# Group norm and pattern attention over NHWC tokens on one core: fifteen chunks held in SBUF over a change of batch instead of ten

## Chip, core and metric

The kernel runs on one core of a Trainium2 chip. The metric is the device time of one execution in microseconds. Three runs of the kernel before gave 2384.95, 2385.03 and 2385.36 us; the median is 2385.03 us.

## The reference, cut to what matters

```python
def _gn(v, G=32, eps=1e-5):          # per batch and group of 4 channels, over all tokens
    m = mean(v over H, W, 4 channels); s = var(v over the same)
    return (v - m) / sqrt(s + eps)

pat_k  = pattern @ Wk.T + bk                        # 128 x 128
qry    = _gn(x) @ Wq.T + bq                         # per token
weight = softmax(pat_k @ qry / sqrt(128))           # over 128 patterns
out    = x + weight @ pattern
```

`x` is 8 x 200 x 288 x 128 in float32: 8 batches of 57,600 tokens of 128 channels, 236 MB read at least once and 236 MB written. The statistics of a batch need all its tokens before its first token can be worked on.

## The kernel before, in words

**Tiling.** A batch is 50 chunks of 1152 tokens (128 partitions x 9 tokens, 590 KB). A chunk is 3 groups, a group is 3 tiles of 128 tokens. One group is one step of the main loops, so a batch has 150 steps and the kernel 1200. Group norm is folded into the weights: per batch the scaled matrix `M_sb` and the bias `bias_sb` (nine VectorE, four GpSimd and three TensorE pieces from step 133 to 149 of the batch before).

**A step.** TensorE (L678 to L686) turns the group's tokens by three transposes (`turn_x`, L629), makes the logits of the group before (L649), turns the shifted logits of the group three back (L658) and mixes the patterns of the group four back (L665). VectorE finds each row's smallest negated logit (`smallest`, L500), subtracts (`shift`, L509) and takes the reciprocal of the softmax sum of three groups back (L516). ScalarE copies the turned tokens out of PSUM (L386), shifts one tile (L400), scales (L393), takes the exponential (L406) and issues the store of a finished chunk. GpSimd adds the result to the tokens in place (L371).

**Chunks read in blocks.** For 14 chunks of each batch (`TURNED`, L38; in the first batch only those from chunk 16 on; in the last batch another list, 29 chunks) the tokens are read from DRAM a second time in 32 x 32 blocks (`read_blocks`, L311: four DMAs of 144 KB, in runs of 128 bytes) into one of three buffers `raw_sb`. VectorE then finishes the transpose with one instruction a group (`turn_blocks`, L525), which first waits for the read. Such a group needs no `turn_x` and no copy by ScalarE. The place of these VectorE instructions is written out by hand: step 3w - 7 + 2i for group i of chunk w (`turn_step`, L215). SyncE issues the read nine chunks ahead (`READ_LEAD`).

**Statistics of the next batch.** `bn_stats` runs over slabs: 10 slabs a batch of 5 chunks each, in 5 slab buffers. Slabs 2p and 2p+1 are pair p; a pair takes 32 instructions (L449), which `stats_due` (L527) spreads over the steps from `STATS_FROM[p]` to `STATS_FROM[p+1]`: 0, 30, 60, 85, 110, 134, counting a block transpose as one more item. In a step one of them goes ahead of `shift` if no block transpose is there; the others go at the end of the step.

**Held chunks and the order of SyncE.** The last slabs of a batch stay in SBUF when its statistics are done and are the first chunks worked on: `HELD_FROM` = 8, so slabs 8 and 9, ten chunks. The other 40 (`AGAIN`) are loaded a second time into a ring of 8 chunks, `x_sb` (`load_again`, L261). SyncE walks over the chunks in one queue: at chunk a it waits until a's result is stored, refills its place (`refill`: a slab piece of the next batch if a was a held chunk, else the ring's chunk eight ahead), issues one more slab piece if a is from 7 to 46 (`load_ahead`, L251: slabs 5 to 9 of the next batch, then 0 to 2 of the one after), and issues the four block reads if chunk a + 9 is read in blocks. In the first batch, the ten held chunks are turned before the loop starts.

Of the kernel before, what the change touches and what calls it, by code (L numbers as in the profile page):

```python
# [12 lines left out]
GROUP_CHUNK = 3  # L13
CHUNK_T = TILES * GROUP_CHUNK
SLAB_CHUNKS = 5
SLABS = 10
SLAB_BUFS = 5
PAIRS = SLABS // 2
HELD_FROM = 8
CHUNKS = SLABS * SLAB_CHUNKS  # L20
HELD = (SLABS - HELD_FROM) * SLAB_CHUNKS
AGAIN = CHUNKS - HELD
XBUFS = 8
# [11 lines left out]
RAWS, LAST_RAWS = 3, 6  # L35
READ_LEAD = 9

TURNED = (2, 6, 8, 10, 12, 14, 16, 20, 25, 29, 33, 38, 42, 46)  # L38

LAST_TURNED = (0, 2, 4)  # L40
LAST_GROUPS = len(LAST_TURNED) * GROUP_CHUNK
BLOCKS_FROM = 16


TURNED_AHEAD = HELD * GROUP_CHUNK
STATS_FROM_FIRST = (0, 33, 58, 83, 109, 134)
RING_READ_LEAD = 3
HIGHEST = 3.0e38

# [4 lines left out]
STORE_LAG = 7  # L54
STORES = HELD + XBUFS

STATS_FROM = (0, 30, 60, 85, 110, 134)
AHEAD_FROM, AHEAD_FROM_FIRST = 7, 7
SUM_AT, MEAN_AT, SQUARES_AT, MOMENTS_AT, SCALE_AT = 137, 139, 142, 144, 147
POOL_VARIANCES_AT, POOL_SQUARES_AT, POOL_RSTD_AT = 133, 136, 141  # L60
NORM_PE, NORM_DVE, NORM_POOL = 3, 9, 4
# [2 lines left out]
def program(nc, x, pattern, Wq, bq, Wk, bk, out):  # L64
    B, H, W_, C = x.shape
# [1 line left out]
    assert C == P and K == P  # L67
    tokens = H * W_
    assert tokens == P * CHUNKS * CHUNK_T
    assert SLABS == 2 * SLAB_BUFS and XBUFS + RAWS >= HELD  # L70
    CW = C // NG
    W1 = C + 1
    inv_sqrt_d = float(C) ** -0.5
# [9 lines left out]
    with ExitStack() as ctx:  # L83
# [84 lines left out]
        def wait_group(eng, done, g):  # L168
            if g >= 0:
                eng.wait_ge(done, g + 1)  # L170

        def input_chunk(a):

            return AGAIN + a if a < HELD else a - HELD

        def chunk_place(b, a):
            if a < HELD:
                return slab[:, (HELD_FROM + a // SLAB_CHUNKS) % SLAB_BUFS, a % SLAB_CHUNKS, :]
            return x_sb[:, (b * AGAIN + a - HELD) % XBUFS, :]
# [6 lines left out]
        def in_blocks(w):  # L186

            b, a = divmod(w, CHUNKS)
            return w >= BLOCKS_FROM and (a % 5 in LAST_TURNED and a > 0 if b == B - 1 else a in TURNED)

# [5 lines left out]
        def raw_place(n):  # L196

            if n < first_last:
                return n % RAWS, n // RAWS
            return RAWS + (n - first_last) % LAST_RAWS, (n - first_last) // LAST_RAWS  # L200

        def raw_of(n):

            i = raw_place(n)[0]
            return raw_sb[:, i, :] if i < RAWS else slab[:, (i - RAWS) // SLAB_CHUNKS, (i - RAWS) % SLAB_CHUNKS, :]

        def raw_reader(n):

            if n < RAWS:
                return XBUFS + n if XBUFS + n < HELD else -1  # L210
            if n < first_last:
                return by_blocks[n - RAWS]
            return by_blocks[n - LAST_RAWS] if n >= first_last + LAST_RAWS else -1
# [12 lines left out]

        by_steps = [g for g in range(TURNED_AHEAD, G) if g not in turned_at]
        turn_number = {g: TURNED_AHEAD + e for e, g in enumerate(by_steps)}
        turn_number.update((g, g) for g in range(TURNED_AHEAD))

        def x_columns(g):

            if g < XBUFS * GROUP_CHUNK:
                a, i = divmod(g, GROUP_CHUNK)
                return x_sb[:, a, i * TILES * P:(i + 1) * TILES * P]
            if g < TURNED_AHEAD:
                a, i = divmod(g - XBUFS * GROUP_CHUNK, GROUP_CHUNK)
# [9 lines left out]
        @block.sync  # L247
        def _(sp):
            def load_piece(b, j, i):
                buf = j % SLAB_BUFS  # L250
                sp.dma_start(slab[:, buf, i, :],  # L251
                             x_chunks[b * CHUNKS + j * SLAB_CHUNKS + i]).then_inc(slab_loaded[buf], 16)

            def wait_pair(b, p):
                sp.wait_ge(pair_used, b * PAIRS + p + 1)

            def load_again(r):

                b, i = divmod(r, AGAIN)
                if b < B:  # L260
                    sp.dma_start(x_sb[:, r % XBUFS, :], x_chunks[b * CHUNKS + i]).then_inc(x_loaded[r % XBUFS], 16)  # L261

            def wait_stored(w):
                sp.wait_ge(out_stored[w % STORES], (w // STORES + 1) * 16)

            for j in range(SLABS):
                if j >= SLAB_BUFS:
                    wait_pair(0, (j - SLAB_BUFS) // 2)
                for i in range(SLAB_CHUNKS):
                    load_piece(0, j, i)  # L270
            for j in range(HELD_FROM - SLAB_BUFS):
                wait_pair(0, (j + SLAB_BUFS) // 2)
                for i in range(SLAB_CHUNKS):
                    load_piece(1, j, i)

            def refill(w):

                b, a = divmod(w, CHUNKS)
                if a < HELD:
                    if b + 1 < B:  # L280
                        load_piece(b + 1, HELD_FROM - SLAB_BUFS + a // SLAB_CHUNKS, a % SLAB_CHUNKS)
                else:
                    load_again(b * AGAIN + a - HELD + XBUFS)

            def load_ahead(b, a):

                at = a - (AHEAD_FROM if b else AHEAD_FROM_FIRST)
                if at < 0 or at >= HELD_FROM * SLAB_CHUNKS:
                    return
                j, i = SLAB_BUFS + at // SLAB_CHUNKS, at % SLAB_CHUNKS  # L290
                to = b + 1 + j // SLABS
                if to >= B:
                    return
                if i == 0:
                    wait_pair(b + 1, (j - SLAB_BUFS) // 2)
                load_piece(to, j % SLABS, i)

            def load_first(i):

                wait_group(sp, logits_ready, i * GROUP_CHUNK + GROUP_CHUNK - 1)  # L300
                load_again(i)

            def read_blocks(w):

                n = block_number[w]
                wait_group(sp, logits_ready, raw_reader(n) * GROUP_CHUNK + GROUP_CHUNK - 1)
                b, a = divmod(w, CHUNKS)
                blocks = x_chunks[b * CHUNKS + input_chunk(a)].rearrange(
                    "(i p) (t j c) -> j p t i c", i=BLOCKS, j=BLOCKS, c=BLOCK)
                for j in range(BLOCKS):  # L310
                    sp.dma_start(  # L311
                        raw_of(n)[j * BLOCK:(j + 1) * BLOCK, :].rearrange("p (t i c) -> p t i c", i=BLOCKS, c=BLOCK),
                        blocks[j]).then_inc(blocks_read[raw_place(n)[0]], 16)

            for i in range(RING_READ_LEAD):
                load_first(i)
            for w in range(B * CHUNKS):
                b, a = divmod(w, CHUNKS)
                if w + RING_READ_LEAD < XBUFS:
                    load_first(w + RING_READ_LEAD)  # L320
                wait_stored(w)
                refill(w)
                load_ahead(b, a)
                if w + READ_LEAD in block_number:
                    read_blocks(w + READ_LEAD)
# [49 lines left out]
        def _(act):  # L375
# [5 lines left out]
            def evacuate_x(g):  # L381
                e = turn_number[g]
                if e >= TURNED_AHEAD + DOUBLE:
                    wait_group(act, logits_ready, by_steps[e - TURNED_AHEAD - DOUBLE])
                act.wait_ge(x_turned, e + 1)
# [44 lines left out]
        def _(dve):  # L430
# [96 lines left out]
            def stats_due(b, k):  # L527


                begin = STATS_FROM if b else STATS_FROM_FIRST  # L530
                if b + 1 >= B or k >= begin[PAIRS]:
                    return []
                p = max(i for i in range(PAIRS) if begin[i] <= k)
                first, span = b * STEPS + begin[p], begin[p + 1] - begin[p]
                turn = [first + at in turns for at in range(span)]
                whole = NG + sum(turn)
                done, taken = 0, 0
                for at in range(k - begin[p] + 1):
                    taken += turn[at]
                    due = min(max(whole * (at + 1) // span - taken - done, 0), NG - done)  # L540
                    done += due
                return [(p, group) for group in range(done - due, done)]
# [11 lines left out]
            for g in range(G):  # L554
                b, k = divmod(g, STEPS)
# [30 lines left out]
        def _(pe):  # L586
# [82 lines left out]
            for g in range(TURNED_AHEAD):  # L669
                if g % (SLAB_CHUNKS * GROUP_CHUNK) == 0:  # L670
                    j = HELD_FROM + g // (SLAB_CHUNKS * GROUP_CHUNK)
                    pe.wait_ge(slab_loaded[j % SLAB_BUFS], 16 * SLAB_CHUNKS * (j // SLAB_BUFS + 1))
# [40 lines left out]
```

## Time and profile before

| | |
|---|---|
| three runs, median | 2385.03 us (2384.95 to 2385.36) |
| the profiled execution | 2385.72 us |
| its span, first to last instruction | 2383.6 us |
| TensorE busy | 2298.1 us (96%) |
| VectorE, ScalarE busy | 2157.4, 2171.7 us (91% each) |
| GpSimd busy | 1227.8 us (52%) |
| SyncE's DMA queue, ScalarE's DMA queue | 70.8%, 25.5% of the 16 engines' span |
| mean granted TensorE clock | 0.997 |

All engine times of this document are from the profiled execution; it was 0.69 us above the median of the three runs, and 2.1 us of it lie outside its span. A DMA share is the time that packets took, as a share of 16 engines times the stretch. In a row, PE is TensorE's matmuls, PEld its weight loads, DVE is VectorE, ACT is ScalarE, POOL is GpSimd and SP is SyncE.

### The profile page before, as it was taken

Reading aid. Unit: us, or ns where it says so; the run is one execution under the profiler, and the core shown is the slowest. Engines: PE = TensorE matmul, PEld = TensorE weight load, DVE = VectorE, ACT = ScalarE, POOL = GpSimd, SP = SyncE. Lnnn points to the kernel's source line nnn. Section 1 sums busy time; section 2 is a strip of 40 time slices with the busy share of each in tenths; the row PEclk is TensorE's granted clock in tenths of the full one; section 3 lists DMA queues with packets and bytes.
Section 4 is the critical chain, followed back from the end, with each engine's and each line's share of the span. In section 5 each row is a group of like instructions: output and inputs, shape, how many; then the busy total and the mean of one; then the engine's idle time right before and its main releaser. Section 6 shows DMA issues by size and latency. Waiting matters only on the chain.

```text
span 2383.6 us, 71786 instructions
## 1 busy us (share of the span) xinstructions
PE 2298.1 (96%) x20583; PEld 2288.5 (96%) x20583; DVE 2157.4 (91%) x11321; ACT 2171.7 (91%) x6838; POOL 1227.8 (52%) x1241
## 2 busy tenths in 40 slices
PE   0699999999999999999999999999999999999998
PEld 0599999999999999999999999999999999999998
DVE  6899998999989998999989999899998999988887
ACT  0499999999999999999999999999999999999998
POOL 0155555555555555555555555555555555555555
PEclk9999999999999999999999999999999999999999
DMA  9799999999999999999999999999999999798997
GB/s 385 308 309 322 325 338 308 289 333 340 336 284 300 349 315 334 288 326 326 335 328 266 328 336 331 320 288 331 321 330 317 295 312 341 242 236 212 284 272 219
DMA packets 727696, 736.85 MB, mean 309 GB/s; under 512 B 583568, under 2 KB 583952, under 8 KB 727312
## 3 DMA queue, kind: packets, MB, share of 16 engines
q1 hardware_dynamic: 668992, 496.12, 70.8%
q10 hardware_dynamic: 58320, 236.15, 25.5%
q8 instruction: 175, 2.87, 0.5%
q14 instruction: 209, 1.71, 0.2%
HBM read 496.24 MB, written 235.93 MB: 307 GB/s over the span
## 4 chain that ended last, share of the span: by engine, by line
PE 95%; DVE 2%; DMA 2%; SPq 0%; issue 0%; POOL 0%; ACT 0%; POOLq 0%; DVEq 0%; ACTq 0%
PE logit_ps L649 34%; PE mix_ps L665 34%; PE turn_ps L658 16%; PE xT_ps L629 11%; DVE stats L449 2%; DMA slab<-in_x_dram 2%; SPq L251 0%; PE logit_ps L608 0%; PE logit_ps L615 0%; ACT y_sb L393 0%; DVE shift_sb L500 0%; PE logit_ps L602 0%; DVE shift_sb L509 0%; POOLq L83 0%; POOL x_sb L371 0%
## 5 line engine op out<-in xcount | busy, mean ns | idle before, releaser
L371 POOL TENSOR_TENSOR x_sb<-x_sb,y_sb 128x384 f32<-128x384 f32 x960 | 963.0, 1004 | 837.1 <-ACT y_sb L393 836.9
L393 ACT ACTIVATE y_sb<-mix_ps,rsum 128x128 f32<-128x128 f32 x3600 | 1055.1, 369 | 71.1 <-DVE rsum L516 45.0
L500 DVE CUSTOM_DVE_ANT_0 shift_sb<-logit_ps,bias_sb 128x128 f32<-128x128 f32 x3600 | 895.7, 299 | 173.1 <-PE logit_ps L649 164.5
L665 PE MATMUL mix_ps<-pat_aug,prob_sb 128*128 128x129 f32 x7200 | 1002.1, 275 | 1.1 <-ACT prob_sb L406 1.1
L665 PEld LDWEIGHTS mix_ps<-pat_aug,prob_sb 128*128 128x128 f32 x7200 | 898.2, 192 | 2.4 <-ACT y_sb L393 1.7
L649 PE MATMUL logit_ps<-M_sb,xT_sb 128*128 128x128 f32 x4842 | 673.0, 275 | 0.0
L449 DVE BATCH_NORM_STATS2 stats<-slab 128x6 f32<-128x360 f32 x1280 | 652.6, 520 | 5.9 <-DMA slab<-in_x_dram 5.9
L406 ACT ACTIVATE prob_sb<-turn_ps 128x384 f32<-128x384 f32 x1200 | 607.4, 506 | 1.6 <-PE turn_ps L658 1.4
L649 PEld LDWEIGHTS logit_ps<-M_sb,xT_sb 128*128 128x128 f32 x4842 | 604.4, 192 | 0.0
L658 PE MATMUL turn_ps<-ident,shift_sb 128*128 128x128 f32 x3600 | 589.1, 273 | 0.0
L400 ACT ACTIVATE shift_sb<-shift_sb,low_sb 128x128 f32<-128x128 f32 x1200 | 485.4, 405 | 13.8 <-DVE low_sb L500 13.8
L509 DVE TENSOR_TENSOR shift_sb<-logit_ps,shift_sb 128x256 f32<-128x256 f32 x1200 | 484.7, 404 | 5.5
L386 ACT ACTIVATE xT_sb<-xT_ps 128x384 f32<-128x384 f32 x807 | 396.9, 492 | 47.5 <-PE xT_ps L629 9.0
L658 PEld LDWEIGHTS turn_ps<-ident,shift_sb 128*128 128x128 f32 x3600 | 434.0, 142 | 0.0
L371 POOL TENSOR_TENSOR slab<-slab,y_sb 128x384 f32<-128x384 f32 x240 | 241.0, 1004 | 209.7 <-ACT y_sb L393 209.7
L500 DVE DVE_READ_ACCUMULATOR2_ANT logit_ps<- 128x1 f32 x2400 | 341.9, 142 | 0.0
L629 PE MATMUL xT_ps<-ident,x_sb 128*128 128x128 f32 x1998 | 326.9, 273 | 0.0
L629 PEld LDWEIGHTS xT_ps<-ident,x_sb 128*128 128x128 f32 x1998 | 240.8, 141 | 0.0
L649 PE MATMUL logit_ps<-M_sb,raw_sb 128*128 128x128 f32 x1692 | 235.4, 275 | 0.0
L649 PEld LDWEIGHTS logit_ps<-M_sb,raw_sb 128*128 128x128 f32 x1692 | 211.4, 192 | 0.0
L516 DVE RECIPROCAL rsum<-mix_ps 128x3 f32<-128x3 f32 x1200 | 204.8, 171 | 3.7 <-PE mix_ps L665 3.5
L525 DVE STREAM_TRANSPOSE raw_sb<-raw_sb 128x384 f32<-128x384 f32 x276 | 165.9, 601 | 0.0
(55 smaller groups left out, 575.2 us busy)
## 6 DMA issues: line engine op xcount, KB each, us to landing
slab<-in_x_dram SPq DMA_DIRECT2D x400, 576.0 KB, 8.3
x_sb<-in_x_dram SPq DMA_DIRECT2D x320, 576.0 KB, 6.7
out_dram<-x_sb ACTq DMA_DIRECT2D x320, 576.0 KB, 6.2
raw_sb<-in_x_dram SPq DMA_DIRECT2D x368, 144.0 KB, 6.8
out_dram<-slab ACTq DMA_DIRECT2D x80, 576.0 KB, 4.9
slab<-in_x_dram SPq DMA_DIRECT2D x116, 144.0 KB, 6.0
Wk_sb<-in_L_conv_Wk_dram ACTq DMA_DIRECT2D x1, 64.0 KB, 4.3
pat_aug<-in_L_conv_pattern_dram ACTq DMA_DIRECT2D x1, 64.0 KB, 5.5
```

The costliest lines, as they stand in the source:

```text
L371: pool.tensor_tensor(group_columns(g), group_columns(g), y_sb[:, g % DOUBLE, :], ALU.add).then_inc(added, 1)
L386: act.activation(x_columns(g), xT_ps[:, e % BANKS, 0:TILES * P], ACT.Copy).then_inc(x_cols, 1)
L393: last = act.activation(tile(y_sb, g % DOUBLE, t), tile(mix_ps, g % BANKS, t, C, W1), ACT.Copy, scale=rsum[:, g % RING, t:t + 1])
L400: act.activation(own, own, ACT.Identity, bias=low_sb[:, g % RING:g % RING + 1], scale=-1.0).then_inc(last_shifted, 1)
L406: act.activation(prob_sb[:, g % DOUBLE, :], turn_ps[:, g % BANKS, 0:TILES * P], ACT.Exp).then_inc(probs, 1)
L449: done = dve.bn_stats(stats[:, group, p, :], view[:, :, :, group, :])
L500: last = dve.tensor_tensor_reduce(tile(shift_sb, g % RING, t), tile(logit_ps, g % BANKS, t), bias_sb[:, :], 1.0, HIGHEST, ALU.add, ALU.min ...
L509: dve.tensor_tensor(own, low(g).unsqueeze(2).broadcast_to((P, TILES - 1, K)), own, ALU.subtract).then_inc(shifted, 1)
L629: last = pe.transpose(tile(xT_ps, e % BANKS, t), x_now[:, t * C:(t + 1) * C], ident[:, :])
L649: last = pe.matmul(tile(logit_ps, g % BANKS, t), x_columns(g)[:, t * P:(t + 1) * P], M_sb[:, b % 2, :], start=True, stop=True)
L658: last = pe.transpose(tile(turn_ps, g % BANKS, t), tile(shift_sb, g % RING, t), ident[:, :])
L665: last = pe.matmul(tile(mix_ps, g % BANKS, t, W1, W1), tile(prob_sb, g % DOUBLE, t), pat_aug[:, :], start=True, stop=True)
```

## The change

`HELD_FROM` becomes 7, so slabs 7, 8 and 9 are held: 15 chunks. 35 chunks a batch are loaded a second time instead of 40. Of these 15, ten are turned ahead of the loop in the first batch, as before. `TURNED` has 16 chunks instead of 14. The statistics' pairs start at steps 0, 44, 67, 89, 112 and end at 134, in every batch. `load_ahead` issues its 35 slab pieces (40 before) by a table: none before chunk 11, two a chunk at 11 to 14, 18 to 21, 26 and 27, one a chunk at 15, 16, 22, 23 and from 28 to 38.

```diff
-HELD_FROM = 8
+HELD_FROM = 7
-TURNED = (2, 6, 8, 10, 12, 14, 16, 20, 25, 29, 33, 38, 42, 46)
+TURNED = (3, 7, 9, 11, 13, 15, 17, 19, 21, 25, 29, 33, 37, 41, 45, 48)
-TURNED_AHEAD = HELD * GROUP_CHUNK
-STATS_FROM_FIRST = (0, 33, 58, 83, 109, 134)
+AHEAD_CHUNKS = 10
+TURNED_AHEAD = AHEAD_CHUNKS * GROUP_CHUNK
-STATS_FROM = (0, 30, 60, 85, 110, 134)
-AHEAD_FROM, AHEAD_FROM_FIRST = 7, 7
+STATS_FROM = (0, 44, 67, 89, 112, 134)
+AHEAD_AT = (11, 11, 12, 12, 13, 13, 14, 14, 15, 16, 18, 18, 19, 19, 20, 20, 21, 21, 22, 23,
+            26, 26, 27, 27, 28, 29, 30, 31, 32, 33, 34, 35, 36, 37, 38)
...
             if n < RAWS:
-                return XBUFS + n if XBUFS + n < HELD else -1
+                return XBUFS + n if XBUFS + n < AHEAD_CHUNKS else -1
...
             def load_ahead(b, a):
-                at = a - (AHEAD_FROM if b else AHEAD_FROM_FIRST)
-                if at < 0 or at >= HELD_FROM * SLAB_CHUNKS:
-                    return
-                j, i = SLAB_BUFS + at // SLAB_CHUNKS, at % SLAB_CHUNKS
-                to = b + 1 + j // SLABS
-                if to >= B:
-                    return
-                if i == 0:
-                    wait_pair(b + 1, (j - SLAB_BUFS) // 2)
-                load_piece(to, j % SLABS, i)
+                for at in range(HELD_FROM * SLAB_CHUNKS):
+                    j, i = SLAB_BUFS + at // SLAB_CHUNKS, at % SLAB_CHUNKS
+                    to = b + 1 + j // SLABS
+                    if AHEAD_AT[at] != a or to >= B:
+                        continue
+                    if i == 0:
+                        wait_pair(b + 1, (j - SLAB_BUFS) // 2)
+                    load_piece(to, j % SLABS, i)
...
-                begin = STATS_FROM if b else STATS_FROM_FIRST
+                begin = STATS_FROM
```

## Rows read from the trace of the kernel before

**Rows 1.** The page's busy times: each engine's time, share of the span and instructions.

```profile
PE 2298.1 (96%) x20583; PEld 2288.5 (96%) x20583; DVE 2157.4 (91%) x11321; ACT 2171.7 (91%) x6838; POOL 1227.8 (52%) x1241
```

**Rows 2.** The chain that ended last, by line, as shares of the span.

```profile
PE logit_ps L649 34%; PE mix_ps L665 34%; PE turn_ps L658 16%; PE xT_ps L629 11%; DVE stats L449 2%; DMA slab<-in_x_dram 2%; SPq L251 0%; PE logit_ps L608 0%; PE logit_ps L615 0%; ACT y_sb L393 0%; DVE shift_sb L500 0%; PE logit_ps L602 0%; DVE shift_sb L509 0%; POOLq L83 0%; POOL x_sb L371 0%
```

**Rows 3.** Timeline, TensorE: start us, us, line; steps without and with `turn_x`.

```profile
106.21 0.83 PE L649 MATMUL logit_ps<-M_sb,x_sb 128*128 128x128 f32 x6
...
107.88 0.83 PE L649 MATMUL logit_ps<-M_sb,x_sb 128*128 128x128 f32 x6
...
500.67 0.83 PE L649 MATMUL logit_ps<-M_sb,xT_sb 128*128 128x128 f32 x6
...
502.66 0.83 PE L649 MATMUL logit_ps<-M_sb,xT_sb 128*128 128x128 f32 x6
```

**Rows 4.** A window of batch 1: engines' busy us (x), PEclk, DMA share, GB/s.

```profile
495.80:544.40 48.60, 48.60 (x441) 48.60 (x440) 45.54 (x240) 46.51 (x147) 25.39 (x26) 1.00 1.03 330
```

**Rows 5.** Timeline, VectorE, batch 1, steps 36 to 38, each waiting on no other engine.

```profile
452.57 0.51 DVE L449 BATCH_NORM_STATS2 stats<-slab 128x6 f32<-128x360 f32 x1
452.99 0.28 DVE L500 CUSTOM_DVE_ANT_0 shift_sb<-logit_ps,bias_sb 128x128 f32<-128x128 f32 x1
...
454.48 0.17 DVE L516 RECIPROCAL rsum<-mix_ps 128x3 f32<-128x3 f32 x1
454.59 0.29 DVE L500 CUSTOM_DVE_ANT_0 shift_sb<-logit_ps,bias_sb 128x128 f32<-128x128 f32 x1
...
456.04 0.17 DVE L516 RECIPROCAL rsum<-mix_ps 128x3 f32<-128x3 f32 x1
```

**Rows 6.** Timeline, TensorE, the logits and the mix of the same moment.

```profile
451.77 0.72 PE L649 MATMUL logit_ps<-M_sb,raw_sb 128*128 128x128 f32 x5
...
452.66 0.90 PE L665 MATMUL mix_ps<-pat_aug,prob_sb 128*128 128x129 f32 x6
```

**Rows 7.** DMA queues and issues, 400 to 680 us, batches 1 and 2: packets, MB, share.

```profile
q1 hardware_dynamic: 74943, 60.02, 72.4%
q10 hardware_dynamic: 7056, 28.90, 26.6%
...
slab<-in_x_dram SPq DMA_DIRECT2D x50, 576.0 KB, 7.9
out_dram<-x_sb ACTq DMA_DIRECT2D x40, 576.0 KB, 6.5
x_sb<-in_x_dram SPq DMA_DIRECT2D x38, 576.0 KB, 6.9
raw_sb<-in_x_dram SPq DMA_DIRECT2D x53, 144.0 KB, 6.6
out_dram<-slab ACTq DMA_DIRECT2D x9, 576.0 KB, 4.5
```

**Rows 8.** The same view, 2110 to 2370 us, the last batch.

```profile
q1 hardware_dynamic: 128848, 36.28, 63.8%
...
x_sb<-in_x_dram SPq DMA_DIRECT2D x35, 576.0 KB, 6.3
slab<-in_x_dram SPq DMA_DIRECT2D x104, 144.0 KB, 6.1
```

**Rows 9.** The same view, 10 to 90 us, slab loads alone.

```profile
q1 hardware_dynamic: 7983, 32.73, 101.6%
```

**Rows 10.** L311 for chunk 29 of batch 3, then the block transpose that waits for it.

```profile
L311 SPq DMA_DIRECT2D raw_sb<-in_x_dram x4: 584/1808/3562, 1093.4 to 1099.2; - x4
...
DMA to landing us min/median/max: 6.4/7.0/7.2
```
```profile
1108.29 0.60 DVE L525 STREAM_TRANSPOSE raw_sb<-raw_sb 128x384 f32<-128x384 f32 x1
```

**Rows 11.** Waits: SyncE's in batch 1, VectorE's on slabs in the loop.

```profile
SPq L261 <- DMA out_dram<-x_sb: 91.0, 15, 10.2
```
```profile
DVE stats L449 <- DMA slab<-in_x_dram: 2.1, 3, 1.4
```

More of the change, by code:

```diff
@@ L69, in program @@
     assert tokens == P * CHUNKS * CHUNK_T
-    assert SLABS == 2 * SLAB_BUFS and XBUFS + RAWS >= HELD
+    assert len(AHEAD_AT) == HELD_FROM * SLAB_CHUNKS
+    assert SLABS == 2 * SLAB_BUFS and XBUFS + RAWS >= AHEAD_CHUNKS
     CW = C // NG
```

## The prediction

> **What bounds the kernel now.** I read the busy times first: TensorE is busy for 96% of the span, VectorE and ScalarE for 91% [rows 1]. The chain that ended last says the same more sharply: 95% of the span is TensorE's, in its four lines, and the rest is mostly the first statistics, before the loop [rows 2]. In the loop, then, a step costs what TensorE issues in it. The timeline gives two prices: logits to logits takes 1.67 us where nothing is turned by TensorE (106.21 to 107.88) and 1.99, say 2.00, where `turn_x` is in the step (500.67 to 502.66) [rows 3]. A group turned by blocks is worth 0.333 us. A batch with 42 such groups should take 42 x 1.667 + 108 x 2.00 = 286.0 us plus under 1 us for the norm's small products; a window of batch 1 bears this out: between its ends lie the transposes of steps 62 to 86, 4 groups in blocks and 21 turned, 4 x 1.67 + 21 x 2.00 = 48.7 us, and it is 48.60 us long with TensorE busy all through [rows 4].
>
> Two other resources are close behind. VectorE is busy for 45.54 us of that window, and its DMA share is 1.03 [rows 4]. The change pushes on both, so both have to be costed by stretch, not by their mean.
>
> **Part 1, two more chunks a batch in blocks.** Batches 0 to 6 each go from 14 to 16 (the first, where only chunks from 16 on count, from 8 to 10); the last is untouched. That is 14 chunks, 42 groups: 42 x 0.333 = 14.0 us off TensorE's path. ScalarE loses 42 copies and VectorE gains 42 transposes. SyncE issues 56 more block DMAs.
>
> **Part 2, the statistics' windows.** From a stretch in which VectorE waited for nobody [rows 5]: a step with a block transpose and no late statistics takes 454.59 - 452.99 = 1.60 us; a step with one early statistics instruction takes 456.04 - 454.59 + 0.11 (reciprocal to the next step's start, 454.48 to 454.59) = 1.56, of which I take 1.54 since the same gap after a reciprocal is 0.09 when a statistics instruction follows; each late one adds 452.99 - 452.57 = 0.42 to 0.43. The new table, by the rule of `stats_due`:
> - steps 44 to 67, 23 steps: 9 with a transpose, 14 with an early one, 18 late ones: 9 x 1.60 + 14 x 1.54 + 18 x 0.43 = 43.7 us. TensorE's floor there: 12 groups in blocks and 11 turned, 12 x 1.667 + 11 x 2.00 = 42.0 us. VectorE is 1.7 us short.
> - steps 67 to 89: 6, 16 and 16: 9.6 + 24.6 + 6.9 = 41.1 us against 5 x 1.667 + 17 x 2.00 = 42.3. It fits, with little over; the other two are the same or easier. Steps 0 to 44 have ample room (about 71 against 83 us).
>
> Before, steps 30 to 60 held 32 and 11 in 30 steps, and the shorter pairs had 24 or 25 steps with 5 or 6 transposes, about 44.5 against 48.0 us. How late may VectorE be before TensorE feels it? It began a step at 452.99 [rows 5], half a microsecond after that step's logits ended at 451.77 + 0.72, and the mix beside it took 0.90 instead of 0.83 us [rows 6]: the tolerance is just below 0.5 us. So 1.7 us short costs 1.2 to 1.7 us a batch; I take 1.5, since ends of the stretch are uneven. Times 7: +10.5 us (8.4 to 12).
>
> **Part 3, the DMAs.** Two equations give the queue's prices. In 400 to 680 us queue q1 took 72.4% of 280 = 202.7 us for 88 whole chunks and 53 block quarters; in the last batch 63.8% of 260 = 165.9 us for 35 and 104 [rows 7, 8]. Solved: 1.68 us a whole chunk, 1.03 a quarter, 4.1 us a chunk in blocks. A store takes 26.6% of 280 over 49 = 1.52 us [rows 7]. With slab loads alone a chunk took 101.6% of 80 us for 32.73 MB, that is 1.47 us [rows 9]; this is my lower price.
>
> Per batch: before, 90 x 1.68 + 14 x 4.1 + 50 x 1.52 = 285 us of 286.6. After, 85 x 1.68 + 16 x 4.1 + 76 = 284 us of the 284.6 that TensorE would need. The five loads saved pay for the two chunks in blocks, and nothing is left over. What matters is the order. SyncE at chunks 11 to 21 issues 11 refills and 18 pieces ahead (11 before), with 3 block reads and 11 stores beside them: 29 x 1.68 + 12.3 + 16.7 = 77.7 us, in 11 chunks of which 5 are in blocks, 61 us of TensorE. Before, it was 66 us in 63. The difference is 13.7 us of demand more than time, while SyncE's iterations 7 to 10, which had such loads, now have none that could be kept for later.
>
> Who waits: the block reads sit in the same queue behind those loads, and VectorE waits for them in order, so `shift` and with it TensorE wait too. Their slack before is small: the last of chunk 29's quarters was issued at 1099.2, landed at most 7.2 us later, and its transpose began at 1108.29 [rows 10]: 1.9 us. The ring's loads are issued eight chunks ahead, 45 us, and have room. What softens it: 2 us of slack; up to 29 x 0.21 = 6 us if the loads come nearer to the lower price when the queue is full; and SyncE did wait, 91.0 us in batch 1 for stores [rows 11], so part of the time q1 was not full. 13.7 - 2 - 6 leaves 5.7, and less the queue's empty moments I take 3.5 us late a batch: +24.5 us over 7 batches. Bounds: 0 (absorbed) and 8 a batch, beyond which TensorE's own delay gives the queue its time back.
>
> **Part 4, edits with one answer.** Slabs 2 and 3, for pair 1, are refilled up to chunk 9 and used from step 44; the margin is nearly as before (chunk 4, step 30). Pair 4's slabs come eight chunks earlier than its use; the 2.1 us that VectorE waited for slabs in the loop go [rows 11]: -1 us, as VectorE's tolerance hid half. The start loses five slab loads that followed the last needed one, and its chain of loads and statistics stays: 0. ScalarE gets lighter.
>
> **Sum**, against the profiled 2385.7 us: -14.0 + 10.5 + 24.5 - 1.0 = +20.0, so 2405.7; the median of the runs was 0.7 us below, so 2405.
>
> **The rivals.**
> - *The queue takes the bunches and the statistics alone cost* (the other side). The queue has the 2 us, the lower price and its empty moments, and the stretch is ridden out; it decides if the block reads for chunks 21, 25 and 29 land under 2 us later than before. Then -14.0 + 8.4 to 12 - 1.0: 2378.5 to 2382. For: TensorE shows almost no stall before although the share stands at 1.0, so a share of 1.0 is not itself a stall. Against: a slack of 1.9 us. Chance 0.22, a third of it beyond 0.2%.
> - *The whole gain.* VectorE's shortage is hidden as well, 2371. Against: 43.7 us of work in 42.0. Chance 0.06.
> - *The bunches run at the steady price.* Nothing gets faster in a full queue, lateness reaches 7 to 10 us a batch and also hits later block reads, one in four chunks: -14 + 10.5 + 49 to 70 - 1 = 2430 to 2450. In numbers of rate: 43 chunks of 590 KB, 25.4 MB, in 61 us is 416 GB/s, where the window with mixed traffic moved 330 [rows 4]. Against: 32.73 MB in 80 us is 409 GB/s [rows 9]. Chance 0.20. The Trainium skill, "DMA: Bandwidth & Descriptors", section Specifications, gives about 358 GB/s as a core's limit at HBM; by that rule the 25.4 MB take 71 us, 10 us too long, which speaks for this rival and against the change. The trace's 409 GB/s of reads does not agree with it.
> - *Pair 1's slabs come late* and VectorE waits at step 44, 1 to 2 us a batch on top of rival one: 2386 to 2395. Chance 0.10. For: the refills before it are one step tighter. Against: no pieces ahead load the queue then.
>
> **How the numbers follow.** The forecast, late block reads at 2390 to 2425, gets 0.42. A measurement here can tell about 0.2%, 4.8 us. Faster: 0.06 + 0.07 = 0.13. Same: 0.15 + 0.04 from the last rival = 0.19. Slower: 0.42 + 0.20 + 0.06 = 0.68. The range leaves out the whole gain and the far half of the third rival: 2378 to 2440.
>
> **What would show it.** Right: waits of VectorE in L525 (or a gap before it released by a DMA) around steps 56 to 85 of each batch; block reads landing 9 us or more after issue there; VectorE busy without gap in steps 44 to 67, with TensorE idle before its mix or its logits 1 to 2 us; batches of about 287 to 289 us instead of 286.6; L629 down by 126 instructions, L525 up by 42. Wrong: batches of 284.6 to 286 us, no wait on DMA in front of L525; then the queue absorbed the bunches. A DMA share under 0.97 in the stretch would make Part 3's prices wrong. If steps 44 to 67 show no stall, Part 2's are.

## The result: 1.5% slower

The changed kernel took 2421.93 us (median; 2415.43 to 2429.19, 4 runs) against 2385.2 us before on the same chip (2384.95 to 2386.18, 4 runs): a ratio of 1.0148, 95% interval 1.0132 to 1.0164. Its profiled execution took 2422.16 us with a span of 2419.9 us, 36.4 us above the profiled execution of before. The forecast of slower was right and the time lay in the range; 2405 was 17 us too low. The changed kernel's own runs spread over 14 us where those of before spread over 1.

### The profile page after: what moved, and what is told of

It is laid out like the page before. It is cut to its first block, busy times and chain, and to the rows that moved or that the text cites. A ratio compares the mean times of both kernels' runs of the same rounds, so it can differ in the third digit from the quotient of the medians.

```text
span 2419.9 us, 71471 instructions
## 1 busy us (share of the span) xinstructions
PE 2307.5 (95%) x20457; PEld 2291.5 (95%) x20457; DVE 2169.9 (90%) x11363; ACT 2160.1 (89%) x6796; POOL 1228.5 (51%) x1241
## 4 chain that ended last, share of the span: by engine, by line
PE 82%; SPq 6%; DMA 5%; DVE 4%; ACT 1%; issue 1%; POOL 0%; POOLq 0%; DVEq 0%; ACTq 0%
PE logit_ps L650 29%; PE mix_ps L666 29%; PE turn_ps L659 14%; PE xT_ps L630 9%; SPq L312 5%; DVE stats L450 2%; DMA raw_sb<-in_x_dram 2%; DMA slab<-in_x_dram 2%; DMA out_dram<-x_sb 1%; DVE shift_sb L501 1%; ACT y_sb L394 1%; DVE shift_sb L510 1%; SPq L254 0%; POOL x_sb L372 0%; ACT prob_sb L407 0%
## 5 line engine op out<-in xcount | busy, mean ns | idle before, releaser
L372 POOL TENSOR_TENSOR x_sb<-x_sb,y_sb 128x384 f32<-128x384 f32 x840 | 843.0, 1004 | 759.3 <-ACT y_sb L394 758.4
L650 PE MATMUL logit_ps<-M_sb,xT_sb 128*128 128x128 f32 x4590 | 645.2, 277 | 24.6 <-DVE shift_sb L510 24.6
L650 PEld LDWEIGHTS logit_ps<-M_sb,xT_sb 128*128 128x128 f32 x4590 | 578.9, 193 | 26.8 <-DVE shift_sb L510 26.8
L372 POOL TENSOR_TENSOR slab<-slab,y_sb 128x384 f32<-128x384 f32 x360 | 361.4, 1004 | 315.0 <-ACT y_sb L394 315.0
L387 ACT ACTIVATE xT_sb<-xT_ps 128x384 f32<-128x384 f32 x765 | 379.3, 496 | 46.0 <-PE xT_ps L630 16.2
L630 PE MATMUL xT_ps<-ident,x_sb 128*128 128x128 f32 x1647 | 271.8, 274 | 0.0
L650 PE MATMUL logit_ps<-M_sb,raw_sb 128*128 128x128 f32 x1944 | 270.4, 275 | 0.0
L650 PEld LDWEIGHTS logit_ps<-M_sb,raw_sb 128*128 128x128 f32 x1944 | 242.9, 192 | 0.0
L526 DVE STREAM_TRANSPOSE raw_sb<-raw_sb 128x384 f32<-128x384 f32 x318 | 190.8, 600 | 42.9 <-DMA raw_sb<-in_x_dram 42.9
L630 PEld LDWEIGHTS xT_ps<-ident,x_sb 128*128 128x128 f32 x1647 | 200.8, 143 | 0.0
```

The source lines that it names most:

```text
L372: pool.tensor_tensor(group_columns(g), group_columns(g), y_sb[:, g % DOUBLE, :], ALU.add).then_inc(added, 1)
L387: act.activation(x_columns(g), xT_ps[:, e % BANKS, 0:TILES * P], ACT.Copy).then_inc(x_cols, 1)
L630: last = pe.transpose(tile(xT_ps, e % BANKS, t), x_now[:, t * C:(t + 1) * C], ident[:, :])
L650: last = pe.matmul(tile(logit_ps, g % BANKS, t), x_columns(g)[:, t * P:(t + 1) * P], M_sb[:, b % 2, :], start=True, stop=True)
```

## The profile after

The busy times, which answer to [rows 1]:

```profile
PE 2307.5 (95%) x20457; PEld 2291.5 (95%) x20457; DVE 2169.9 (90%) x11363; ACT 2160.1 (89%) x6796; POOL 1228.5 (51%) x1241
```

TensorE has 126 instructions fewer, VectorE and ScalarE 42 more and 42 fewer, as counted. Yet TensorE is busy for longer, with less to do: that is the first thing to ask about. The chain that ended last, against [rows 2]:

```profile
PE logit_ps L650 29%; PE mix_ps L666 29%; PE turn_ps L659 14%; PE xT_ps L630 9%; SPq L312 5%; DVE stats L450 2%; DMA raw_sb<-in_x_dram 2%; DMA slab<-in_x_dram 2%; DMA out_dram<-x_sb 1%; DVE shift_sb L501 1%; ACT y_sb L394 1%; DVE shift_sb L510 1%; SPq L254 0%; POOL x_sb L372 0%; ACT prob_sb L407 0%
```

Before, 95% was TensorE's, now its four lines have 81%. 5% of the span is SyncE's queue at L312, the issue of block reads, and another 2% is their landing. These are shares of the path, not what the reads cost. (Most lines moved by one: L525 is now L526, L311 is L312.) The waits, VectorE's and TensorE's, name the same place:

```profile
DVE raw_sb L526 <- DMA raw_sb<-in_x_dram: 42.9, 17, 6.0
PE logit_ps L650 <- DVE shift_sb L510: 25.3, 11, 4.5
```

VectorE waited 17 times for a block read, 42.9 us in all. One such stall is that of chunk 29 in batch 1. SyncE's timeline (start, us, line, count), with the last reads before it:

```profile
487.19 5.45 SPq L254 DMA_DIRECT2D slab<-in_x_dram  x6
...
500.25 12.99 SPq L312 DMA_DIRECT2D raw_sb<-in_x_dram  x4
...
523.67 17.70 SPq L312 DMA_DIRECT2D raw_sb<-in_x_dram  x4
```

and the four reads with their landing:

```profile
L312 SPq DMA_DIRECT2D raw_sb<-in_x_dram x4: 728/2454/11937, 523.7 to 539.9; - x4
...
DMA to landing us min/median/max: 4.0/11.0/16.4
```

SyncE gave 17.70 us to issuing four quarters, 11.94 of them to one; I read this as the issue standing still behind a full queue. The first two landed 15.2 and 16.4 us after their issue. The last landed only 4.0 us after its own, but it was issued 16.2 us after the first, and VectorE waits for all four. In batch 3 of the kernel before, this chunk's four were issued within 5.8 us and landed after 7.2 us at most [rows 10]. VectorE's and TensorE's timelines then show who paid:

```profile
543.85 0.58 DVE L526 STREAM_TRANSPOSE raw_sb<-raw_sb 128x384 f32<-128x384 f32 x1 [4.23 <-DMA raw_sb<-in_x_dram]
```
```profile
544.79 0.94 PE L650 MATMUL logit_ps<-M_sb,xT_sb 128*128 128x128 f32 x6 [2.71 <-DVE shift_sb L510]
...
546.33 1.63 PE L666 MATMUL mix_ps<-pat_aug,prob_sb 128*128 128x129 f32 x6 [0.28 <-ACT prob_sb L407]
```

TensorE was idle for 2.71 us, and then its instructions took up to twice as long: a mix 1.63 us, where it takes 0.83 to 0.91. The windows around the stalls (us; busy us and count of PE, PEld, DVE, ACT, POOL; granted clock; DMA share; GB/s) show it for batches 0 to 6, with two stalls in batch 4:

```profile
255.00:261.00 6.00, 5.72 (x37) 5.52 (x36) 5.03 (x27) 4.97 (x15) 2.99 (x3) 0.72 1.03 392
545.00:551.00 6.00, 5.72 (x37) 5.51 (x37) 4.96 (x28) 5.09 (x16) 2.66 (x3) 0.72 1.02 407
835.00:841.00 6.00, 5.09 (x31) 5.09 (x32) 5.42 (x28) 4.28 (x14) 2.01 (x2) 0.72 1.00 388
1101.00:1107.00 6.00, 4.63 (x27) 4.63 (x28) 4.93 (x24) 3.83 (x12) 2.00 (x2) 0.72 0.98 370
1391.00:1401.00 10.00, 7.30 (x41) 7.30 (x42) 6.67 (x33) 5.46 (x17) 3.01 (x3) 0.66 0.94 320
1467.00:1473.00 6.00, 5.53 (x35) 5.53 (x36) 5.35 (x30) 4.73 (x16) 2.00 (x2) 0.72 1.02 411
1688.00:1698.00 10.00, 7.35 (x41) 7.35 (x42) 6.72 (x33) 5.51 (x17) 3.01 (x3) 0.66 1.03 396
2054.00:2060.00 6.00, 5.73 (x37) 5.57 (x36) 4.93 (x25) 4.86 (x15) 3.02 (x3) 0.72 1.09 337
```

Six windows of 6 us at 0.72 and two of 10 us at 0.66 lose 6 x 6 x 0.28 + 2 x 10 x 0.34 = 16.9 us against a full clock. The window over nearly the whole loop gives the other half of the bill:

```profile
115.00:2380.00 2265.00, 2237.74 (x19944) 2230.19 (x19944) 2056.60 (x10968) 2101.73 (x6629) 1198.17 (x1202) 0.99 0.96 299
```

TensorE is idle there for 2265.0 - 2237.7 = 27.3 us. Idle time and clock together are 44.2 us.

## The experiments

Four theories. **Backlog** (the forecast's Part 3): at chunks 11 to about 31 more DMA time is asked for than passes, and whatever in the queue has the least slack, the block reads, comes late. **Order**: the reads stand behind the bunch of the same chunk; issued first, they would be in time. **Total**: the whole batch asks for too much DMA time, wherever it lies. **Statistics**: VectorE's work in steps 44 to 67 is the cost, not DMAs. Ratios compare a kernel with the kernel before on the same chip. That kernel took 2385.2 to 2386.8 us on the chips used, so a difference to the changed kernel, which ran on another chip, can be off by some 2 us besides the spread of the runs.

**Less DMA work.** The pieces loaded ahead bring only half of their columns. This leaves out the other half of those tokens, in the statistics and in the chunks held; instructions of the engines stay the same.

```diff
-                    load_piece(to, j % SLABS, i)
+                    load_piece(to, j % SLABS, i, CHUNK_T * C // 2)
```

> The kernel after, but each piece ahead brings only the first half of its chunk's columns (the statistics of the next batches are then of partly old data, and held chunks are partly old). It takes 35 x 0.8 = 29 us of DMA time a batch away, 15 of them at chunks 11 to 21. Theory Backlog (in chunks 11 to 21 the queue is given more than it moves): no waits before the block transposes, the clock stays whole, 14.0 us gained by TensorE, and only the statistics' shortage in steps 44 to 67 is left, 0.74 us a batch by the trace of the kernel after: 2376 to 2380 us. Theory Statistics: 2410 us or more.

It took 2376.99 us (2376.53 to 2377.72, 4 runs; ratio 0.9954, interval 0.9937 to 0.997). Its busy times, its loop, and TensorE's logits at one step of batches 1, 2 and 3:

```profile
PE 2288.0 (96%) x20457; PEld 2276.0 (96%) x20457; DVE 2169.6 (91%) x11363; ACT 2154.8 (91%) x6796; POOL 1228.3 (52%) x1241
```
```profile
115.00:2360.00 2245.00, 2243.54 (x20170) 2239.45 (x20169) 2077.38 (x11087) 2120.29 (x6705) 1212.07 (x1216) 1.00 0.92 273
```
```profile
464.23 0.83 PE L650 MATMUL logit_ps<-M_sb,xT_sb 128*128 128x128 f32 x6
...
749.55 0.83 PE L650 MATMUL logit_ps<-M_sb,xT_sb 128*128 128x128 f32 x6
...
1035.20 0.83 PE L650 MATMUL logit_ps<-M_sb,xT_sb 128*128 128x128 f32 x6
```

The same rows of the kernel before:

```profile
464.71 0.83 PE L649 MATMUL logit_ps<-M_sb,raw_sb 128*128 128x128 f32 x6
...
751.29 0.83 PE L649 MATMUL logit_ps<-M_sb,raw_sb 128*128 128x128 f32 x6
```

No wait for a block read is left, TensorE is idle for 1.5 us only and at full clock. So the late DMAs cost 2421.9 - 2377.0 = 44.9 us, 6.4 a batch, and idle time and clock account for 27.3 - 1.5 + 16.9 = 42.7 of them. This also answers why TensorE was busy for longer with less to do: its 20457 instructions, the same in both kernels, took 2307.5 us in the changed one and take 2288.0 here, 19.5 us less, near the 16.9 of the clock. The run isolates the statistics too: a batch takes 749.55 - 464.23 = 285.32 us where before it took 286.58. Six groups fewer turned should take 2.0 off; 1.26 came, so VectorE's shortage costs 0.74 us (1.07 in the next batch, 285.65 us), if the 2.0 came in full. Statistics as the main cause is out.

**Half of the change.** The kernel before with the new list of 16 chunks alone.

```diff
-TURNED = (2, 6, 8, 10, 12, 14, 16, 20, 25, 29, 33, 38, 42, 46)
+TURNED = (3, 7, 9, 11, 13, 15, 17, 19, 21, 25, 29, 33, 37, 41, 45, 48)
```

> The kernel before with the 16 chunks of the kernel after in blocks, and nothing else of the change (ten chunks held, old statistics' steps, pieces ahead one a chunk). Whole gain 14 us. Theory Total: 90 x 1.68 + 16 x 4.1 + 76 = 293 us of DMA in batches of 284.6: 6 to 8 us late a batch, 2410 to 2430 us. Theory Order: without a bunch the reads keep most of their 1.9 us of slack, 2372 to 2385 us.

It took 2401.98 us (2396.76 to 2406.54, 4 runs; 1.0065, 1.0044 to 1.0086), between the two forecasts. With its waits:

```profile
DVE raw_sb L525 <- DMA raw_sb<-in_x_dram: 13.5, 5, 4.2
...
DVE stats L449 <- DMA slab<-in_x_dram: 9.8, 9, 2.4
```

Two more chunks in blocks are already too much without the room that the held chunks make; three of the five late reads are those of chunk 21 (the others 19 and 48), none that of 25 or 29. Of the 9.8 us for slabs, 5.5 lie in the loop, the rest before it.

**Order.** The changed kernel with the block reads issued ahead of the refill and the pieces of the same chunk.

```diff
-                refill(w)
-                load_ahead(b, a)
                 if w + READ_LEAD in block_number:
                     read_blocks(w + READ_LEAD)
+                refill(w)
+                load_ahead(b, a)
```

> The kernel after, but SyncE issues the four block reads of an iteration before that iteration's refill and pieces ahead, not behind them. Theory Order (the reads are late because they stand behind two or three whole chunks in a full queue): each read starts up to 3 x 1.5 = 4.5 us earlier, VectorE's wait before the block transposes falls from 42.9 us to under 10, and the time to 2378 to 2390 us. Theory Total (16 chunks in blocks and the rest fill the DMA engines for the whole batch, in any order): the lateness goes over to slabs or ring or stays, 2405 to 2425 us. Theory Statistics (VectorE has too much in steps 44 to 67): no change, 2415 to 2425 us.

It took 2413.64 us (2409.35 to 2424.03, 4 runs; 1.0125, 1.0095 to 1.0154), far above theory Order's forecast and inside theory Total's, and VectorE's wait shrank by a fifth:

```profile
DVE raw_sb L526 <- DMA raw_sb<-in_x_dram: 34.4, 12, 5.7
```

It moved from chunks 25 and 29 mostly to 33, and to 29. Order is worth 8 us of 45, if the spread of the runs allows even that.

**Total.** The changed kernel without chunks 3 and 9 in blocks, which are read outside the crowded stretch: 14 chunks a batch.

```diff
-TURNED = (3, 7, 9, 11, 13, 15, 17, 19, 21, 25, 29, 33, 37, 41, 45, 48)
+TURNED = (7, 11, 13, 15, 17, 19, 21, 25, 29, 33, 37, 41, 45, 48)
```

> The kernel after without the chunks 3 and 9 in TURNED, so 14 chunks a batch in blocks, with the dropped reads issued where nothing is bunched (at chunks 44 and 0). TensorE gets the 42 groups less 6 (chunks of the first batch from 16 on keep theirs), 36 x 0.333 = 12 us, back. Theory Order: the waits at chunks 25 and 29 stay as they are, 2430 to 2438 us. Theory Total: 8 us a batch less for the DMA engines, the waits mostly go, 2385 to 2405 us.

It took 2432.4 us (2426.12 to 2441.71, 4 runs; 1.0196, 1.017 to 1.0223): slower by 10.5 us than with them.

```profile
DVE raw_sb L526 <- DMA raw_sb<-in_x_dram: 41.4, 20, 6.0
```

Nothing was won back. 8.2 us less DMA time a batch outside the stretch left the waits as they were, and TensorE got the 36 groups back to turn (12.0 us). For the changed kernel, Total is out in its plain form.

**Spread.** The same 35 pieces one a chunk or so, up to chunk 41.

```diff
-AHEAD_AT = (11, 11, 12, 12, 13, 13, 14, 14, 15, 16, 18, 18, 19, 19, 20, 20, 21, 21, 22, 23,
-            26, 26, 27, 27, 28, 29, 30, 31, 32, 33, 34, 35, 36, 37, 38)
+AHEAD_AT = (11, 11, 12, 13, 13, 14, 15, 15, 16, 17, 18, 19, 20, 21, 22, 22, 23, 24, 25, 26,
+            27, 28, 29, 30, 31, 32, 33, 34, 35, 36, 37, 38, 39, 40, 41)
```

> The kernel after, but the 35 pieces ahead are spread: at chunks 11 to 21 there are 14 of them where there were 18, and single ones follow up to chunk 41. Theory Order, in its form that the bunch is what delays the reads: the reads for chunks 25 and 29 find a shorter queue (3 or 4 pieces, 5 us less by chunk 20), the waits fall by half or more, 2385 to 2400 us. Theory Total: the same bytes, the same waits at other chunks, 2410 to 2425 us. Theory Statistics: no change.

It took 2392.91 us (2385.55 to 2401.87, 10 runs; 1.0037, 1.0021 to 1.0052). The bunches were worth 29 us of the 45, and the wait fell to 18.1 us in 7 times. With the reads first as well:

> Pieces ahead spread, and the block reads of an iteration issued before its loads. Theory Backlog: the order inside an iteration only moves the lateness by the 1 or 2 chunks in front, worth 1.5 to 3 us of slack, so against the spread alone (2392.9) some of its 18 us of waits go: 2380 to 2392 us. Theory Order (standing behind the own iteration's loads is what counts): 2377 to 2381 us, no waits left.

It took 2388.26 us (2381.99 to 2392.86, 10 runs; 1.0001, 0.9992 to 1.0011). The reads are in time, and now the slabs of pair 4 are not:

```profile
DVE stats L450 <- DMA slab<-in_x_dram: 13.7, 10, 3.1
```

Five of these waits, 10.1 us, lie in the loop, the others before it.

**Lead.** The changed kernel, and the spread one, with the reads for chunks 29 to 48, 3 and 7 issued 11 chunks ahead instead of 9, that for 25 ten ahead.

```diff
-                if w + READ_LEAD in block_number:
-                    read_blocks(w + READ_LEAD)
+                if w in issued_at:
+                    read_blocks(issued_at[w])
```

> The kernel after, bunches and all, but the reads for the chunks in blocks that lie four apart (25 to 48, 3 and 7) are issued 10 or 11 chunks ahead, not 9: 5.7 to 11 us earlier for 25 and for 29 on. Theory Backlog: the queue's backlog in the bunch was 5 to 6 us beyond the slack; one chunk of lead takes it up for 25, two for 29 and later: waits under 10 us, 2377 to 2395 us. If the engines have no time left over a whole batch (theory Total), the lead is used up within a batch or two and waits go on in batches 2 to 6, or pass to the ring or the slabs: 2400 us or more.

> Pieces ahead spread and the longer lead of the block reads together, 16 chunks in blocks, 15 held. Theory Backlog: no waits before block transposes; 2385.5 - 14.0 + 7 x 0.74 = 2376.7, with a slab or two late in pair 4 (its slack was 1 to 7 us with the spread) 2376 to 2381 us, faster than both kernels. Theory Total: 2385 us or more.

They took 2411.91 us (2405.47 to 2416.31, 4 runs; 1.0098, 1.0077 to 1.0118) and 2416.4 us (2413.7 to 2422.67, 4 runs; 1.0122, 1.0103 to 1.0141). No block read is waited for in either. What waits instead is TensorE for the ring in the first, VectorE for pair 4's slabs in the second:

```profile
PE xT_ps L637 <- DMA x_sb<-in_x_dram: 20.1, 11, 3.5
```
```profile
DVE stats L457 <- DMA slab<-in_x_dram: 30.9, 12, 5.5
```

Of the 30.9 us, 26.4 lie in the loop, one wait in each of batches 0 to 6. The first gains 10 us on the changed kernel, the second loses 23 on the spread one. Both of theory Backlog's forecasts missed, by 17 and 35 us, and both times lie where those of theory Total stood. What the waits show is that earlier reads come at the price of another load of the same stretch; that the lead would be almost free, as I had forecast, was wrong. The plain form of Total is not saved by it: the next kernels leave the number of chunks in blocks at 16.

**Demand moved out of the stretch.** Still 16 chunks a batch, but 1, 5, 26 and 40 take the place of 25, 29, 37 and 41. Alone on the changed kernel, with the spread, and with reads first besides:

```diff
-TURNED = (3, 7, 9, 11, 13, 15, 17, 19, 21, 25, 29, 33, 37, 41, 45, 48)
+TURNED = (1, 3, 5, 7, 9, 11, 13, 15, 17, 19, 21, 26, 33, 40, 45, 48)
```

> The kernel after with its bunches, and only the chunks in blocks moved as above. At chunks 11 to 21 the reads are 2 (for 21 and 26), where they were 3, so 4.1 us less in a stretch that was 5 to 6 us late. Theory Backlog: most of the waits at 25 to 29 go, some at 33 stay: 2380 to 2400 us. Theory Total: 2415 to 2425 us.

> Pieces ahead spread, and the 16 chunks in blocks chosen so that fewer reads fall into the loaded stretch: 1, 3, 5, 7, ... 21 by twos, then 26, 33, 40, 45, 48. The reads issued at chunks 11 to 31 are 4 (for 21, 26, 33, 40), where the kernel after has 5; their DMA time, 4.1 us each, goes to chunks 42 to 46, where no pieces ahead are issued. In the first batch two chunks fewer count, so TensorE gains 12.0 us, not 14.0. Theory Backlog (demand of the stretch against its time): with the spread's 18 us of waits as the start, a read and the lateness behind it less per batch, waits under 5 us in all, 2385.5 - 12.0 + 5.2 = 2378.7, with some slab waits 2378 to 2384 us. Theory Total (the whole batch's DMA time counts, unchanged here): 2390 to 2400 us.

> The same with the block reads of an iteration issued before its loads. Theory Backlog: the reads gain 1.5 to 3 us of slack, the slabs of pair 4 lose it; 2378 to 2383 us, the better of the two if reads were what was late. Theory Total: 2388 us or more.

They took 2379.8 us (2378.01 to 2383.74, 6 runs; 0.9971, 0.9959 to 0.9982), 2378.62 us (2378.33 to 2381.69, 5 runs; 0.9967, 0.9955 to 0.998) and 2378.57 us (2378.21 to 2380.14, 5 runs; 0.9966, 0.9952 to 0.9979). The wait for block reads of the second:

```profile
DVE raw_sb L526 <- DMA raw_sb<-in_x_dram: 0.5, 2, 0.3
```

In iterations 11 to 21 there are now two reads (for chunks 21 and 26) instead of three, in 11 to 31 four instead of five: 4.1 us less in either stretch by the forecast's price. That edit alone took 42 of the 45 us away, with the bunches left as they are. The three versions are faster than the kernel before by some 0.3%, 7 us. All three times lie at Backlog's forecasts (the first 0.2 us under) and below Total's by 9 us or more.

Was it the smaller demand that did it, or that the read with the least slack is no longer issued there? What SyncE issued and what its queue moved in batch 1, 442 to 503 us, first in the changed kernel, then in the first of the three:

```profile
q1 hardware_dynamic: 21230, 12.81, 71.8%
...
slab<-in_x_dram SPq DMA_DIRECT2D x19, 576.0 KB, 7.0
...
raw_sb<-in_x_dram SPq DMA_DIRECT2D x18, 144.0 KB, 5.9
...
x_sb<-in_x_dram SPq DMA_DIRECT2D x2, 576.0 KB, 11.8
```
```profile
q1 hardware_dynamic: 18861, 12.17, 70.4%
...
slab<-in_x_dram SPq DMA_DIRECT2D x18, 576.0 KB, 7.8
raw_sb<-in_x_dram SPq DMA_DIRECT2D x15, 144.0 KB, 6.3
...
x_sb<-in_x_dram SPq DMA_DIRECT2D x3, 576.0 KB, 14.1
```

The changed kernel issued 21 chunks and 18 quarters, 15.04 MB, of which 12.81 moved; the kernel with the moved list issued 14.60 MB, of which 12.17 moved. The kernel before had issued 12.39 and moved 13.33. So the debt at 503 us, some 2.2 to 2.4 MB, is as large with the moved list, and its loads then took longer to land, 503 to 562 us (11.0 and 9.1 us in the changed kernel):

```profile
slab<-in_x_dram SPq DMA_DIRECT2D x14, 576.0 KB, 13.6
...
x_sb<-in_x_dram SPq DMA_DIRECT2D x10, 576.0 KB, 12.0
```

Yet almost nothing waits. The backlog is still there; what is gone is a block read, with its 2 us of slack, issued behind the second bunch (chunk 29's, in iteration 20; chunk 26's stands in iteration 17, which has no pieces ahead). No run has one of the two, the smaller demand or the better place, without the other.

**Is the holding needed?** The same list on the kernel before.

> The kernel before (ten chunks held, its statistics' steps, pieces ahead one a chunk from 7 to 46) with the 16 chunks in blocks at the moved places. TensorE gains 12.0 us; the statistics' steps are not crowded, so 2385.5 - 12.0 = 2373.5 if nothing waits. Theory Backlog, in which holding 15 chunks is what makes room: five loads a batch more (8.4 us), pieces ahead still issued at 42 to 46 where the reads for 1, 3 and 5 now stand; waits at block reads or at pair 4's slabs of 2 to 5 us a batch, 2385 to 2405 us. If the places alone were the matter: 2373 to 2378 us.

It took 2434.32 us (2425.01 to 2444.91, 5 runs; 1.021, 1.0189 to 1.0231), 29 us above the upper end of Backlog's forecast. VectorE waits for block reads again, mostly for chunks 5, 19 and 21:

```profile
DVE raw_sb L525 <- DMA raw_sb<-in_x_dram: 37.7, 15, 3.9
```

So the list is no gain by itself. Where five more chunks are held, there are no pieces at chunks 7 to 10 nor at 42 to 46 and five loads fewer, and 16 chunks in blocks fit; without, they don't. Which of these counts was not separated.

## Why the prediction was right, and where its sizes were off

**Part 1, right.** 126 transposes of TensorE gone, in the lines of L630:

```profile
L630 PE MATMUL xT_ps<-ident,x_sb 128*128 128x128 f32 x1647 | 271.8, 274 | 0.0
L630 PE MATMUL xT_ps<-ident,slab 128*128 128x128 f32 x738 | 122.6, 279 | 48.1 <-DMA slab<-in_x_dram 46.6 <-ACT x_sb L387 0.8
```

2385 against 2511 (1998 and 513) before, and VectorE's L526 has 318 + 87 = 405 against 363. The -14.0 us were not measured alone. The half-load kernel agrees with them: -14.0 and 7 times 0.74 for the statistics are -8.8, and it measured -9.8 (2376.99 against 2386.81 in its comparison), but the 0.74 was itself found by taking 2.0 us a batch for the turned groups.

**Part 2, the mechanism right, the size half.** 1.5 us a batch was forecast, 0.74 measured (1.07 in another batch), so +5.2 for +10.5. The term that was too large is the count of VectorE's work. In the changed kernel the steps 44 and 67 of batch 1 begin at

```profile
470.85 0.28 DVE L501 CUSTOM_DVE_ANT_0 shift_sb<-logit_ps,bias_sb 128x128 f32<-128x128 f32 x1
...
513.87 0.28 DVE L501 CUSTOM_DVE_ANT_0 shift_sb<-logit_ps,bias_sb 128x128 f32<-128x128 f32 x1
```

and VectorE has no gap between them: 43.02 us, not 43.7. It is 1.0 us short of TensorE's 42.0, not 1.7, and TensorE lost 0.74 to 1.07, nearly all of it. One sign did not come: TensorE was to stand idle for 1 to 2 us there, but it was busy for 60.91 of 61.00 us (first window below), so the delay does not show as idle time in the profile.

**Part 3, right in mechanism and place, too small.** It said 3.5 us a batch, +24.5; it was 6.4, +44.9. As it said, VectorE waits at L526 in the steps of chunks 25 and 29, and the refills and slabs are not late. Part of the delay arose otherwise than told: not only did reads land late behind the loads in the queue, SyncE could not issue the last quarters in time. The 6.4 us have two parts that are seen: TensorE's idle time, (27.3 - 1.5) / 7 = 3.7 us a batch, is nearly what was forecast; another 16.9 us, 2.4 a batch, are the clock, for which the sum had no term. That is the term it lacked. Some 2 us of the 44.9 stay unexplained.

That the idle time came out right is no proof of each term in it. The 13.7 us were called demand more than time; they are how much that excess grew (77.7 - 61 against 66 - 63), which was the right thing to take only if the kernel before had just fitted. Up to 6 us were set off because loads would near the lower price in a full queue, and this did come. In 442 to 562 us the queue took

```profile
q1 hardware_dynamic: 37094, 26.99, 73.7%
...
slab<-in_x_dram SPq DMA_DIRECT2D x29, 576.0 KB, 8.5
...
x_sb<-in_x_dram SPq DMA_DIRECT2D x10, 576.0 KB, 10.0
...
raw_sb<-in_x_dram SPq DMA_DIRECT2D x28, 144.0 KB, 6.4
```

88.4 us for 39 chunks and 28 quarters, where the forecast's prices give 39 x 1.68 + 28 x 1.03 = 94.4, 6% less. Over the whole batch it is 3%: 200.5 us for 84 chunks and 63 quarters in 400 to 680 us, against 206.0.

```profile
q1 hardware_dynamic: 86801, 58.78, 71.6%
```

How much the slack and the queue's empty moments gave was not measured. The windows over chunks 11 to 21 and the ones after show how the debt goes on:

```profile
442.00:503.00 61.00, 60.91 (x547) 60.62 (x546) 58.44 (x310) 57.34 (x183) 33.09 (x33) 1.00 1.00 314
503.00:562.00 59.00, 55.98 (x484) 55.15 (x484) 52.78 (x278) 51.11 (x162) 28.12 (x29) 0.97 1.01 342
```

The DMA engines have no free moment in either, and TensorE is stalled only in the second, when the reads issued into the full queue fall due. A share of 1.0 alone did not tell them apart, nor the kernel before from this one: 1.03 stood in [rows 4] too. What differs from the kernel before is the work issued and not yet done.

**Part 4.** Nothing in the loop waits for the statistics' slabs, as said; the waits for them that are left lie before it. The -1 us is within the rest.

**Sum.** Forecast -14.0 + 10.5 + 24.5 - 1.0 = +20.0; measured 5.2 and 44.9 with the -14.0 and -1 left as forecast make +35, against +36.4 in the profiled executions. The size that failed is Part 3's, by 20 us, of which 17 are the clock; Part 2's, 5 us too large, hid some of it. Batches took about 290 to 296 us from the second on, not 287 to 289.

**The rivals.** The queue did not ride it out, and pair 1's slabs were not late. The bunches at the steady price, 2430 to 2450, came nearer than the forecast's 2405: the time lies 8 us below its range. Its later victims, chunks 37 (batches 3 to 6) and 41 (batch 3), did wait. But its mechanism, that nothing gets faster in a full queue, is not what the 6% above says, and idle time reached 3.7 us a batch, not 7 to 10.

The Trainium skill, "DMA: Bandwidth & Descriptors", section Specifications, has about 358 GB/s as a core's limit at HBM, but for a core whose neighbour is idle its section "Measured" has 425 GB/s in a large load. The trace agrees better with the second: 407 and 411 GB/s in two of the 6 us windows above. In the two long windows the DMA engines were busy all the time at 314 and 342 GB/s, less than either. By this case's prices, what fills the queue are the chunks in blocks, at 4.1 us for what costs 1.68 whole.

**Open.** Why a chunk in runs of 128 bytes takes so long in mixed traffic was not tried by itself, nor why single runs of the changed kernel differ by 14 us. That the issue stood still because the queue was full, and that the waits at chunks 37 and 41 come from the same debt, is argued, not shown. Whether the moved list helps by its smaller demand or by its places is open too.

## What to carry to other kernels

Cost DMA demand by stretch against the time that the stretch lasts, with each transfer's price in this traffic, and look for the stretch that runs into debt; the sum over a batch just balanced, and a busy share of 1.0 was there before and after. When something in a full queue is late, priority or a longer lead moved the lateness to the next load here. What cured it was to take a block read, dear and with little slack, out of the full stretch; the debt of the stretch stayed as large. And the price of a stall includes the clock after it.

## What the runs showed of the hardware

A stall of TensorE costs more than its idle time, here 1.6 to 1.7 times as much. After the 2.71 us of idle time at 542 to 545 us the granted clock was 1.00 in 544 to 546 us, 0.57 in 546 to 550 and 1.00 again in 550 to 554, which is 3.4 us at half, the 1.2 GHz level. The same happened in every one of batches 0 to 6, 34 us in all: 16.9 us lost beside 25.8 us of idle time. The kernel before had a granted clock of 1.00 in every stretch of its loop from 110 to 2370 us. The Trainium skill, "TensorE: Matmul & The Clock Gate", in its table of terms, prices time at the lower clock by one minus the ratio of the clocks; by that, 34 us at half lose 17. The trace agrees roughly: the same 20457 instructions kept TensorE busy for 19.5 us more than in the half-load kernel.

The issuing engine is held up as well: four block reads took SyncE 17.70 us to issue at 523.67 us, in the debt, and 3.91 us at 431.92 us, ahead of it. What stands behind them in SyncE's order is then issued late too: the next load went out at 541.42 us, after the last of them.
